# Output norm with its own columns, normalised in a later step, and layer 2's passes written out

### What is the reference?

```python
x = x + layernorm(scan_mixer(layernorm(x), W_hg, W_out))      # x: 1 x 2048 x 128
x = x + layernorm(ffn_part(layernorm(x), ...))                # the output norm is this last one

def ffn_part(x):
    for l in range(2):
        h = shift_token(x)                        # half of the channels from the token before
        q, k, v = split(h @ wqkv[l])              # 8 heads of 64; q, k: l2norm, scale, rotary
        x = x + local_attention(q, k, v) @ wo[l]  # window of 64, the block before is looked at too
        h = layernorm(shift_token(x)) * g + b     # called h2 in the kernel
        a, gate = split(h @ w1[l] + b1)
        x = x + (a * gelu(gate)) @ w2[l] + b2     # called y in the kernel
    return x
```

### What does the change do?

The output norm's means and variances get columns 4 to 7 of `mean_var`, and its roots tiles of their own (`rn_y`, `floored_y`). In step 3 VectorE only computes the variances. GpSimd takes the roots at the end of step 0 of the next pass; VectorE normalises in step 2 of that pass between the gates and the sum, GpSimd adds the input at the end of that step, and the queue stores in its step 3. The ending does this for group 1 of the layer as well as for groups 2 and 3. The second layer's two loop passes are written out as straight code, on every engine.

```diff
--- before.py
+++ after.py
@@ -131,6 +131,7 @@
 
         rn = sb("rn", [P, 2 * HEADS + GT])
         nw_x, nw_t = sb("nw_x", [P, TILES + GT]), sb("nw_t", [P, TILES + GT])
+        rn_y, floored_y = sb("rn_y", [P, GT]), sb("floored_y", [P, GT])
         floored = sb("floored", [P, 2 * HEADS + GT])
         minus_half = sb("minus_half", [P, 2 * HEADS])
         eps = sb("eps", [P, GT])
@@ -261,7 +262,7 @@
 
             body(-1, 0)
             body(0, 0)
-            for layer in range(DEPTH):
+            for layer in range(DEPTH - 1):
                 G0, G1 = GROUPS * layer + 1, GROUPS * (layer + 1) - 1
                 if steps:
                     steps.enter()
@@ -271,9 +272,10 @@
                     body(G, layer)
                 if steps:
                     steps.leave(G1 - G0)
-                if layer < DEPTH - 1:
-                    body(G1, layer)
-                    body(G1 + 1, layer)
+                body(G1, layer)
+                body(G1 + 1, layer)
+            for G in range(GROUPS * (DEPTH - 1) + 1, LAST - 1):
+                body(G, DEPTH - 1)
             body(LAST - 1, DEPTH - 1, 2)
             ending()
 
@@ -444,11 +446,14 @@
                         sp.dma_start(v_mid[cur.slot][64:128, :], v_tok[cur.slot][0:64, :]).then_inc(v_mid_in[cur.slot], 16)
                     if ffn:
                         load_carry(G - 1)
-                if count == GT and not (number and G < 1):
+                    if j == 3 and number and G > GROUPS + 1:
+                        store(G - 2, DEPTH - 1)
+                if count == GT and not (number and (G < 1 or G > GROUPS)):
                     store(G - 1, (G - 1) // GROUPS if number else layer)
 
             def ending():
                 load_h2(LAST - 1)
+                store(LAST - 3, DEPTH - 1)
                 store(LAST - 2, DEPTH - 1)
                 store(LAST - 1, DEPTH - 1)
 
@@ -507,6 +512,12 @@
                 pool.wait_ge(floored_in, n)
                 pool.tensor_tensor(rn[:, 2 * HEADS:], floored[:, 2 * HEADS:], minus_half[:, 0:GT], ALU.pow).then_inc(done, 1)
 
+            def output_roots(n):
+                pool.wait_ge(y_var, n)
+                pool.tensor_tensor(floored_y[:, :], mean_var[:, GT:2 * GT, 1], eps[:, :], ALU.add).then_inc(y_floored, 1)
+                pool.wait_ge(y_floored, n)
+                pool.tensor_tensor(rn_y[:, :], floored_y[:, :], minus_half[:, 0:GT], ALU.pow).then_inc(y_dev, 1)
+
             def add_input(g):
                 pool.wait_ge(y_normed, g + 1)
                 pool.tensor_tensor(y_out[:, :, :], y_out[:, :, :], group_tiles(x_in, g), ALU.add).then_inc(out_ready, 1)
@@ -532,8 +543,6 @@
                         norm_roots(t)
                     if j == 1 and not (number and G < 1):
                         deviation_roots(G, h2_var, h2_floored, h2_dev)
-                    if j == 3 and (G > GROUPS if number else layer == DEPTH - 1):
-                        deviation_roots(G - GROUPS, y_var, y_floored, y_dev)
                     if cur.valid:
 
                         pool.wait_ge(rn_ready, t + 1)
@@ -552,13 +561,16 @@
                             pool.memset(k_t[:, :, 0:WINDOW], 0.0).then_inc(k_carried, 1)
                         else:
                             pool.tensor_copy(k_t[:, :, 0:WINDOW], k_t[:, :, GTOK:GTOK + WINDOW]).then_inc(k_carried, 1)
-                    if j == 3 and (G > GROUPS if number else layer == DEPTH - 1):
-                        add_input(G - 1 - GROUPS)
+                    if j == 0 and number and G > GROUPS + 1:
+                        output_roots(G - 1 - GROUPS)
+                    if j == 2 and number and G > GROUPS + 1:
+                        add_input(G - 2 - GROUPS)
 
             def ending():
                 deviation_roots(LAST, h2_var, h2_floored, h2_dev)
+                add_input(GROUPS - 3)
                 for g in (GROUPS - 2, GROUPS - 1):
-                    deviation_roots(g + 1, y_var, y_floored, y_dev)
+                    output_roots(g + 1)
                     add_input(g)
 
             passes(pool, body, ending)
@@ -1141,7 +1153,7 @@
                 need(dve, ss_floored, a.t)
                 dve.tensor_reduce(ss[:, :], sq[:, :].rearrange("p (h d) -> p h d", h=2 * HEADS), AX.X, ALU.add).then_inc(ss_ready, 1)
 
-            def variances(src, done):
+            def variances(src, done, at=0):
 
                 settle(dve)
                 for k in range(GT):
@@ -1149,7 +1161,7 @@
                 link(last)
                 settle(dve)
                 for k in range(GT):
-                    last = dve.bn_aggr(mean_var[:, k, :], stats[:, k, :])
+                    last = dve.bn_aggr(mean_var[:, at + k, :], stats[:, k, :])
                 last.then_inc(done, 1)
 
             def normalise_tiles(dst, src, ready, n):
@@ -1213,6 +1225,8 @@
             def sum_group(F, layer, attended):
                 dve.wait_ge(down_done, F + 1)
                 dve.wait_ge(stored, 16 + 32 * F if layer == 0 else FIRST_LAYER)
+                if layer == DEPTH - 1:
+                    need(dve, y_normed, F - GROUPS)
                 add = dve.tensor_tensor(y[:, :, :], y_bank[:, :].rearrange("p (k d) -> p k d", k=GT),
                                         attended[:, 1:GT + 1, :], ALU.add)
                 add.then_inc(y_read, 1)
@@ -1225,13 +1239,21 @@
                 if layer == 0:
                     dve.nop().then_inc(y_ready, 1)
 
+            def normalise_out(g):
+                need(dve, stored, FIRST_LAYER + 16 * g)
+                dve.wait_ge(y_dev, g + 1)
+                for k in range(GT):
+                    last = dve.tensor_scalar(y_out[:, k, :], y[:, k, :], mean_var[:, GT + k, 0:1], rn_y[:, k:k + 1],
+                                             ALU.subtract, ALU.mult)
+                last.then_inc(y_normed, 1)
+
             def body(G, layer, count=GT):
                 number = isinstance(G, int)
                 for j in range(count):
                     cur, prev, mid, done, after = (At(G, j, back, layer) for back in range(5))
                     norm, ffn = (j == n and not (number and G < 1) for n in (1, 2))
 
-                    final = j == 3 and (G > GROUPS if number else layer == DEPTH - 1)
+                    final = j == 3 and number and G > GROUPS
 
                     if mid.valid and j != 3:
                         row_max(mid, 0)
@@ -1255,9 +1277,7 @@
                         dve.wait_ge(h2_in, 64 * G)
                         variances(h2, h2_var)
                     if final:
-                        variances(y, y_var)
-                        need(dve, stored, FIRST_LAYER + 16 * (G - 1 - GROUPS))
-                        normalise_tiles(y_out, y, y_dev, G - GROUPS).then_inc(y_normed, 1)
+                        variances(y, y_var, GT)
                     if j == 0 and not (number and not 0 <= G < LAST - 1):
                         split_inputs(G + 1)
                     if ffn:
@@ -1274,6 +1294,8 @@
                         l = (G - 1) // GROUPS if number else layer
                         for c, (c0, cn) in enumerate(CHUNKS):
                             gate(G - 1, l, c, cn)
+                        if number and G > GROUPS + 1:
+                            normalise_out(G - 2 - GROUPS)
                         finish_group(G - 1, l)
                     elif j == 2 and number and G == 0:
                         dve.nop().then_inc(y_read, 1)
@@ -1282,10 +1304,6 @@
             def gates(F, layer):
                 for c, (c0, cn) in enumerate(CHUNKS):
                     gate(F, layer, c, cn)
-
-            def normalise_out(g):
-                need(dve, stored, FIRST_LAYER + 16 * g)
-                normalise_tiles(y_out, y, y_dev, g + 1).then_inc(y_normed, 1)
 
             def ending():
                 third, last = tile(DEPTH * TILES - 2), tile(DEPTH * TILES - 1)
@@ -1301,17 +1319,18 @@
                 add_residual(third)
                 split_h2(LAST - 2)
                 add_residual(last, pt_bank[1])
+                normalise_out(GROUPS - 3)
                 gates(LAST - 2, DEPTH - 1)
                 dve.wait_ge(h2_in, 64 * LAST)
                 variances(h2, h2_var)
                 sum_group(LAST - 2, DEPTH - 1, x_attn)
                 normalise_tiles(h2, h2, h2_dev, LAST).then_inc(h2_ready, 1)
-                variances(y, y_var)
+                variances(y, y_var, GT)
                 split_h2(LAST - 1)
                 normalise_out(GROUPS - 2)
                 gates(LAST - 1, DEPTH - 1)
                 sum_group(LAST - 1, DEPTH - 1, x_last)
-                variances(y, y_var)
+                variances(y, y_var, GT)
                 normalise_out(GROUPS - 1)
 
             passes(dve, body, ending, steps)
```

### What did one profiled run look like?

How to read it: one execution, slowest core, us unless ns; L and a number is a source line. 1 busy time by engine, 2 the same in 40 slices (tenths; PEclk the granted TensorE clock), 3 DMA queues, 4 the chain that set the end, 5 groups by cost and what they waited for, 6 DMA issues and landing times.

```text
span 451.6 us, 11297 instructions
## 1 busy us (share of the span) xinstructions
PE 355.8 (79%) x3832; PEld 292.4 (65%) x3832; DVE 336.2 (74%) x751; ACT 280.7 (62%) x844; POOL 298.5 (66%) x247
## 2 busy tenths in 40 slices
PE   2574055899998999799979998999894979487962
PEld 1263044687786788688868786877784868376851
DVE  6879963787789687977887698689867797574453
ACT  3361263886786777687678676778664768276420
POOL 2200429899989779969994999499856794862032
PEclk9996566999999999999999999999996999889888
DMA  8600042312322043105310521241112410130100
GB/s 271 195 0 0 12 128 49 107 40 46 107 59 60 2 135 73 38 0 142 77 31 11 151 59 31 53 123 44 31 30 89 92 35 0 29 77 0 26 23 23
DMA packets 42366, 28.21 MB, mean 62 GB/s; under 512 B 21667, under 2 KB 36565, under 8 KB 42325
## 3 DMA queue, kind: packets, MB, share of 16 engines
q1 hardware_dynamic: 42325, 27.68, 23.5%
HBM read 13.51 MB, written 3.15 MB: 37 GB/s over the span
## 4 chain that ended last, share of the span: by engine, by line
PE 44%; DVE 23%; POOL 13%; issue 9%; ACT 6%; DMA 2%; SPq 1%; DVEq 1%; POOLq 0%; ACTq 0%
DVE h L1159 5%; PE bank L710 5%; PE upper L692 5%; POOL rn L501 5%; PE bank L755 4%; DVE rot_sin L1135 4%; PE bank L574 3%; DVE rot_cos L1135 2%; PE upper L671 2%; ACT probs L886 2%; POOL rot L541 2%; PE upper L665 2%; PE bank L634 2%; PE bank L747 2%; PE bank L741 2%
## 5 line engine op out<-in xcount | busy, mean ns | idle before, releaser
L886 ACT ACTIVATE probs<-upper,neg_max 128x128 f32<-128x128 f32 x256 | 90.6, 369 | 62.2 <-DVE neg_max L1183 62.1
L501 POOL TENSOR_TENSOR rn<-floored,minus_half 128x16 f32<-128x16 f32 x32 | 93.8, 2931 | 2.7
L526 POOL TENSOR_TENSOR rot<-rot_cos,rot_sin 128x512 f32<-128x512 f32 x32 | 40.9, 1279 | 58.4 <-DVE rot_sin L1135 33.5
L1183 DVE TENSOR_REDUCE neg_max<-upper 128x4 f32<-128x512 f32 x64 | 43.1, 683 | 26.0 <-PE upper L692 25.9
L541 POOL TENSOR_TENSOR rot<-rot,rn 128x1024 f32<-128x1024 f32 x32 | 60.9, 1904 | 1.9
L574 PE MATMUL bank<-wqkv_hi,act_t_hi 128*128 128x512 f32 x96 | 43.8, 457 | 21.4 <-DVE o_tok L1195 13.3
L886 ACT ACTIVATION_READ_ACCUMULATOR probs<-upper,neg_max 128x1 f32 x256 | 52.8, 206 | 0.0
L1135 DVE TENSOR_TENSOR rot_cos<-bank,tab 128x512 f32<-128x512 f32 x64 | 43.6, 681 | 2.0 <-PE bank L578 1.9
L1135 DVE TENSOR_TENSOR rot_sin<-bank,tab 128x512 f32<-128x512 f32 x64 | 43.4, 678 | 0.0
L574 PEld LDWEIGHTS bank<-wqkv_hi,act_t_hi 128*128 128x128 f32 x96 | 18.7, 194 | 36.2 <-issue 23.7
L527 POOL TENSOR_TENSOR rot<-rot_cos,rot_sin 128x512 f32<-128x512 f32 x32 | 41.0, 1280 | 0.0
(11 more groups left out here) (130 smaller groups left out, 885.0 us busy)
## 6 DMA issues: line engine op xcount, KB each, us to landing
v_mid<-v_tok SPq DMA_DIRECT2D x64, 128.0 KB, 2.3
tab_raw<-tables SPq DMA_DIRECT2D x8, 512.0 KB, 3.5
h_tok<-group_in SPq DMA_DIRECT2D x14, 128.0 KB, 3.3
x_res<-group_in SPq DMA_DIRECT2D x28, 64.0 KB, 1.8
wqkv_raw<-wqkv SPq DMA_DIRECT2D x2, 768.0 KB, 6.5
x_in<-x SPq DMA_DIRECT2D x4, 256.0 KB, 3.4
head_scale<-head_scales SPq DMA_DIRECT2D x8, 128.0 KB, 3.9
group_in<-normed SPq DMA_DIRECT2D x4, 256.0 KB
```

The source lines that it names most:

```text
L501: pool.tensor_tensor(rn[:, 0:2 * HEADS], floored[:, 0:2 * HEADS], minus_half[:, :], ALU.pow).then_inc(rn_ready, 1)
L526: pool.tensor_tensor(rot[cur.par][:, :, 0:32], rot_cos[:, :, 0:32], rot_sin[:, :, 32:64], ALU.add).then_inc(rot_added, 1)
L886: last = act.activation(probs[:, h, :], s_bank[half][:, (h % 4) * P:(h % 4 + 1) * P], ACT.Exp, bias=neg_max[a.par][:, h:h + 1], accum_out= ...
L1183: dve.tensor_reduce(neg_max[a.par][:, 4 * half:4 * half + 4], src, AX.X, ALU.max, negate=True).then_inc(max_ready, 1)
```

### How long did it take before?

| what | before |
|---|---|
| time, median of 3 runs (lowest, highest) | 454.61 us (453.0, 455.92) |
| the profiled execution's own time | 453.61 us |
| its span in the trace | 451.6 us |
| PE / PEld busy | 355.8 us (79%) / 292.4 us (65%) |
| DVE busy | 336.2 us (74%) |
| ACT busy | 280.7 us (62%) |
| POOL busy | 298.5 us (66%) |
| mean granted TensorE clock | 0.935 |
| chain that ended last | PE 44%, DVE 23%, POOL 13%, issue 9%, ACT 6%, DMA 2% |

### What did the forecast say?

Between two groups of layer 2 it took a chain through VectorE, GpSimd and TensorE as the bound, no engine alone. Removing 15.5 us and giving back 3 us left 12.5 us net: 454.6 - 12.5 = 442.1 us, range 438 to 448.

### Faster or slower?

Faster: a run takes 3.1% less time than it did.

| what | before | after |
|---|---|---|
| time, median of 4 runs (lowest, highest) | 454.65 us (453.0, 455.92) | 440.3 us (439.73, 440.63) |
| the profiled execution's own time | 453.61 us | 439.73 us |
| its span | 451.6 us | 437.9 us |
| PE / DVE / ACT / POOL busy | 355.8 / 336.2 / 280.7 / 298.5 us | 352.3 / 334.3 / 280.5 / 298.3 us |
| chain that ended last: PE, DVE, POOL, DMA | 44%, 23%, 13%, 2% | 50%, 23%, 8%, 1% |

The ratio to before is 0.9685, 95% interval [0.9652, 0.9718]. Busy time is nearly the same; what went is waiting, and GpSimd's share of the chain falls from 13% to 8%.

The account below looks back on a forecast made before the run.

Parts of the forecast that it names:

- The sum of 15.5 us: Layer 2's two groups with the output norm: taking its root, normalisation, addition and store off the chain removes 7.8 and 7.7 us.
- the account of the first group: First output-norm group of layer 2: next loads queue behind the store, which waits for GpSimd's addition; transposes late, 7.8 us removed.
- What is given back: Estimated 3 us lost: 1 us in each group where moved root or normalisation delays another engine, 1 us in the ending.
- the collision that was forecast: In the ending, GpSimd's addition of 1.27 us meets the normalisation of h2; estimated to cost 1 us.
- The passes written out: Layer 2's loop written out as straight code: leaves the same work, so nothing was put on it.
- The other side: Straight-line passes cost instruction fetches and freed stretches refill with waits; savings vanish, 3 us still paid: about 457.6 us.

### Why was the prediction right, and where one step was wrong?

The time fell from 454.65 to 440.3 us, 14.35 us, where 12.5 us and 442.1 us were forecast, inside the range of 438 to 448.

**The main cause.** In layer 2's first two groups VectorE waited in step 3 for GpSimd's output root, 4.3 us, and then needed 2.6 us for a normalisation that takes 1.1 us elsewhere; everything that VectorE owed the next step, above all o_tok (the attention output, which TensorE's next projections wait for), was late by 6.4 us, and TensorE idled 6.4 and 6.55 us and resumed at half its clock. With GpSimd's root and VectorE's normalisation put back into step 3, and only the columns, the later addition and store and the passes written out kept, the time was 453.61 us, no different from before (ratio 0.9991, 0.9977 to 1.0006). With the root alone put back it was 442.66 us. So of the gain about 11 us are VectorE's wait and slow normalisation in step 3, net of what the move gives back elsewhere, and 2.4 us the root that delayed GpSimd's scaling (by the medians, whose intervals overlap; in the traces it is 1.15 and 1.13 us). The remaining 1 us is not assigned. How the 11 us split between the wait and the stretched normalisation no run separates.

**The sum of 15.5 us** was taken as the delay of two groups against an ordinary one: 7.8 us up to the first group's input transposes and 7.7 us up to the second group's attention products. The traces show 7.9 and 7.5 us. Comparing the same interval with and without the output norm was a sound way to size a chain whose single waits overlap. It even took in the clock, which the prediction did not name: in the second group o_tok to attention products took 6.62 us before and 5.53 us after, 1.1 of the 7.5 us, and right behind the wait the granted clock had been 0.50. The other 6.4 us are the late o_tok.

**The step that failed** is the account of the first group: that its transposes came late because the next group's loads stood behind the store. With the store moved behind those loads, and VectorE left waiting, the kernel took 454.04 us (ratio 0.9992, 0.9972 to 1.0012), and the transposes still came 23.4 us after the sum. In the kernel before, the load chain and the VectorE chain ran side by side and ended within 0.2 us of each other; the transposes stand behind o_tok in TensorE's own order. The chain of waits showed only the one that came last, by 0.18 us. VectorE's wait, whose effect on o_tok the prediction named for the second group only, made o_tok 6.4 us late in the first group as well. That the size came out was partly luck: the change took both chains away at once, so the account did not matter to the sum. Whether the held loads alone would have kept the first group late, once VectorE no longer waited, was not run.

**What is given back** was estimated at 3 us: 1 in each group and 1 in the ending. The traces show 0.31 us after the first group and 0.55 after the second, less than estimated, and 1.34 us in the ending. The 0.31 us sit in the normalisation of h2 beside GpSimd, 4.38 instead of 3.79 us. It took 4.38 and 4.39 us in the two kernels whose root was moved to step 0 and 3.76 to 3.79 us in the five that had the root in step 3, the changed kernel with the root alone put back among them: here the moved root does make GpSimd late, as the estimate had it, at a third of the estimated size. Where the 0.55 us are lost TensorE ran at the lower clock, 0.50 from 392.57 to 395.05 us, where the same work had 1.00 before; the kernel before had such a stretch later (0.54 from 416.43 to 419.85 us). Of the 1.34 us in the ending 0.86 us is the normalisation of the last h2, 1.97 instead of 1.11 us, beside GpSimd's addition of 1.26 us: the collision that was forecast. With the addition run ahead of the root it took 1.12 us again, and the kernel 439.61 us, a gain of the expected size that the times alone do not separate from none. Another 0.47 us is in the transposes of h2 behind it, 1.10 instead of 0.63 us, at a granted clock of 0.50 instead of 1.00. It stayed with the addition moved (1.08 us), so it is not the overlap's; its cause is open.

**The passes written out** were given nothing. Alone they took 453.71 against 454.55 us, ratio 0.9979 (0.9962 to 0.9996): under 1 us, just clear of noise, and no fetch cost that would make the slow outcome. Where so small a gain sits the single profiles do not show.

**The other side**, 457.6 us through instruction fetches and refilled gaps, did not come: the freed stretches were filled by TensorE's own work, which is busy 17.08 of 17.38 us there, against 18.67 of 25.26 before.

### What carries over to other kernels?

An engine that runs in order pays for a round trip to another engine not with the trip's work but with all that stands behind the wait; look for a later place where it idles anyway, give the data columns of its own so that it can live that long, and put both halves of the trip a step apart. Before blaming a transfer that ends a chain of waits, look how long its waiter really stood idle for it: two chains of equal length hide each other, and taking one away alone brings nothing. When work moves to a neighbour's slot, check which pairs of operations now run side by side on VectorE and GpSimd.

### What did the runs show of the hardware?

VectorE's tensor_scalar from SBUF to SBUF did not run beside GpSimd's tensor_tensor. Four of them (128x128 float32) took 1.10 us alone, 2.68 us beside a scaling of 1.90 us, 1.97 us beside an addition of 1.26 us, and 3.79 us before and 4.38 us in the changed kernel where GpSimd had four operations in a row, a single one up to 1.57 us. In the kernel before, GpSimd's scaling and VectorE's normalisation started together:

```profile
391.55 1.90 POOL L541 TENSOR_TENSOR rot<-rot,rn 128x1024 f32<-128x1024 f32 x1
```

The Trainium skill, in SBUF — State Buffer, "Who interferes with whom", says that tensor_scalar in a two-port mode takes the port pair that VectorE shares with GpSimd, and that the loser blocks for the whole instruction. The trace agrees: the longest y_out instruction took 1.914 us where the scaling took 1.90, and the others about 0.34. VectorE's rotary products, which read one operand from PSUM, took 0.68 us each and kept that length beside GpSimd's scaling (382.12 and 382.71 us in the changed kernel, the scaling from 382.35 to 384.25 us).

TensorE's granted clock was 0.50 behind the 6.55 us in which it stood idle, and how long it stayed at that level varied: eight transposes behind such a wait took 1.36 us in one trace and 1.91 us in two others. Behind two waits of 2.83 and 2.84 us for the same work it was 1.00 in one kernel and 0.50 in another, so the wait just ahead does not by itself tell which level is granted.

GpSimd's power of 128 x 4 elements took 1.01 us and that of 128 x 16 took 2.93 us: a root of a few columns is not free where it stands in a chain.
